# Four attention layers: two weight units take homes outside the three slots, and one output projection moves between value products

**Profile.** How to read it: one execution, slowest core, us unless ns; L and a number is a source line. 1 busy time by engine, 2 the same in 40 slices (tenths; PEclk the granted TensorE clock), 3 DMA queues, 4 the chain that set the end, 5 groups by cost and what they waited for, 6 DMA issues and landing times.

```text
span 1217.6 us, 18903 instructions
## 1 busy us (share of the span) xinstructions
PE 1146.4 (94%) x7288; PEld 791.9 (65%) x7289; DVE 640.4 (53%) x1144; ACT 535.9 (44%) x908; POOL 46.8 (4%) x14
## 2 busy tenths in 40 slices
PE   4999899999989999999999999999699999999988
PEld 4885677865768878987898788878333333333333
DVE  4307962048849777976797779777521112111111
ACT  4213672216757745783587358744122112211211
POOL 2110001300040000000000000000000000000000
PEclk9999999999999999999999999999699999999999
DMA  8000020000047244624461456246505509959994
GB/s 309 13 1 1 2 106 35 1 1 1 2 149 276 71 173 174 250 69 172 172 245 74 160 184 229 90 145 243 233 0 198 215 31 365 423 236 403 422 422 195
DMA packets 28666, 197.53 MB, mean 162 GB/s; under 512 B 3664, under 2 KB 4176, under 8 KB 4944
## 3 DMA queue, kind: packets, MB, share of 16 engines
q1 hardware_dynamic: 28624, 196.95, 41.9%
HBM read 196.42 MB, written 0.52 MB: 162 GB/s over the span
## 4 chain that ended last, share of the span: by engine, by line
PE 77%; DVE 10%; ACT 5%; issue 4%; DMA 3%; SPq 0%; DVEq 0%; ACTq 0%
PE bank L1639 14%; PE bank L79 14%; PE bank L80 13%; PE bank L81 13%; PE bank L1668 7%; PE bank L583 5%; PE bank L608 3%; DMA raw<-w_stream 3%; ACT w_hi L88 3%; PE bank L1192 2%; DVE w_lo L97 2%; PE bank L631 2%; DVE s_own L514 2%; DVE raw L514 1%; PE bank L1601 1%
## 5 line engine op out<-in xcount | busy, mean ns | idle before, releaser
L97 DVE TENSOR_TENSOR w_lo<-raw,w_hi 128x2048 fp32r<-128x2048 f32 x71 | 163.8, 2307 | 29.3 <-ACT w_hi L88 29.0
L88 ACT ACTIVATE w_hi<-raw 128x2048 fp32r<-128x2048 f32 x75 | 143.2, 1920 | 35.7 <-PE bank L81 35.3
L1639 PE MATMUL bank<-piece,xg 128*64 128x512 f32 x520 | 141.1, 595 | 0.0
L79 PE MATMUL bank<-hT_hi,w_hi 128*128 128x256 f32 x384 | 109.4, 285 | 5.6 <-DVE hT_lo L971 5.6
L80 PE MATMUL bank<-hT_lo,w_hi 128*128 128x256 f32 x384 | 108.6, 283 | 0.0
L81 PE MATMUL bank<-hT_hi,w_lo 128*128 128x256 f32 x384 | 108.6, 283 | 0.0
L1639 PE MATMUL bank<-raw,xg 128*64 128x512 f32 x328 | 100.9, 618 | 6.0 <-DMA raw<-w_stream 5.5
L1668 PE MATMUL bank<-piece,hidden_T 128*64 128x512 f32 x416 | 94.4, 595 | 0.0
L1572 DVE TENSOR_TENSOR y_lo<-bank,y_hi 128x512 fp32r<-128x512 f32 x13 | 9.0, 692 | 156.8 <-ACT y_hi L1477 156.8
L540 DVE COPY v_all<-bank 128x512 f32<-128x512 f32 x32 | 22.1, 692 | 124.9 <-PE bank L81 124.9
L1563 DVE TENSOR_TENSOR hidden<-bank,silu 128x512 f32<-128x512 f32 x26 | 18.0, 692 | 118.8 <-PE bank L1639 118.8
(11 more groups left out here) (243 smaller groups left out, 2365.1 us busy)
## 6 DMA issues: line engine op xcount, KB each, us to landing
raw<-w_stream SPq DMA_DIRECT2D x96, 1024.0 KB, 4.8
piece<-w_stream SPq DMA_DIRECT2D x72, 1024.0 KB, 13.1
raw<-ctx_t SPq DMA_DIRECT2D x8, 1024.0 KB, 7.1
rows<-layer_rows SPq DMA_DIRECT2D x4, 1280.0 KB, 6.6
raw<-w_cross SPq DMA_DIRECT2D x4, 1024.0 KB, 6.4
v_all<-mask SPq DMA_DIRECT2D x1, 1024.0 KB, 6.8
x_res<-x SPq DMA_DIRECT2D x1, 512.0 KB, 3.7
out<-x_res SPq DMA_DIRECT2D x1, 512.0 KB, 2.8
```

The lines of the kernel that those rows point to most:

```text
L79: pe.matmul(out, w_hi, m_hi, start=first, stop=False)
L88: act.activation(dst[:].rearrange("p k n -> p (k n)"), m.raw[:, s % RING, :], ACT.Copy).then_inc(m.hi_done[s % RING], 1)
L97: eng.tensor_tensor(l_[:].rearrange("p k n -> p (k n)"), m.raw[:, s % RING, :], h[:].rearrange("p k n -> p (k n)").bitcast(F32), ALU.subtr ...
L1639: last = pe.matmul(m.bank[group][strip(s), :], xg_rows(k), m.piece[2 * group + s][:, k, :], start=k == 0, stop=k == KT - 1, tile_position= ...
```

**Old kernel.**

| quantity | before |
|---|---|
| median time (lowest to highest of three) | 1218.27 us (1215.65 to 1219.12) |
| the profiled execution's own time | 1219.56 us |
| span of that execution in the profile | 1217.6 us |
| TensorE (PE) busy in matmuls | 1146.4 us, 94% |
| VectorE (DVE) busy | 640.4 us, 53% |
| ScalarE (ACT) busy | 535.9 us, 44% |
| mean granted TensorE clock | 0.982 of full |

**Task.**

```python
for i in range(L):                     # L, H, D, DH, DF = 4, 16, 512, 64, 2048
    q, k, val = jnp.split(h @ W_qkv[i], 3, axis=-1)
    kr = r @ W_r[i]
    AC = einsum('bqhd,bkhd->bhqk', q + u, k)
    BD = einsum('bqhd,khd->bhqk', q + v, kr)
    prob = softmax((AC + BD) / sqrt(DH))
    vec = einsum('bhqk,bkhd->bqhd', prob, val)
    h = layer_norm(h + vec @ W_o[i], ln1_g[i], ln1_b[i])
    ff = relu(h @ W_ff1[i] + b_ff1[i]) @ W_ff2[i] + b_ff2[i]
    h = layer_norm(ff, ln2_g[i], ln2_b[i])
```

**Modification.** Unit 11 (the second of W_ff1) gets its hi and lo in the upper halves of `ff_hi` and `ff_lo`, free once the layer's scores are done; unit 17 (the last of W_ff2) gets them in `vT_hi` and `vT_lo`, free once the output projection is done. Slot 2 therefore passes from unit 8 straight to unit 14, and from unit 14 to unit 20. The order of the splits on ScalarE and VectorE follows: 10 and 11 earlier, 14 ahead of 13, 15 and 17 after the sixth ReLU, 20 ahead of 18. The load of unit 20 goes ahead of that of unit 19. Batch 0's output projection stands on TensorE after value group 4, and two `vector_lo` stand inside batch 0's layer norm. Behind the layers, the first expert's pieces 10 and 11 are loaded last.

```diff
-def ln_scale(dve, m, step, src, t, n, meanwhile=None, turn=None):
+def ln_scale(dve, m, step, src, t, n, meanwhile=None, turn=None, behind=None):
     if meanwhile is not None:
         step.done(meanwhile())
+    if behind is not None:
+        behind()
     dve.wait_ge(m.ln_rooted, ...)
...
 def sp_layers
-        for k in range(RING, LU + RING):
+        for k in (*range(RING, LU + 1), LU + 2, LU + 1):
...
+def unit_home(m, k):
+    if k == U_FF1 + 1:
+        return [t[:, DF // P // 2:, :].rearrange("p (k a) n -> p k (a n)", a=2) for t in (m.ff_hi, m.ff_lo)]
+    if k == LU - 1:
+        return [t[:].rearrange("p (k a) n -> p k (a n)", a=2) for t in (m.vT_hi, m.vT_lo)]
+    return m.w_hi[k % RING], m.w_lo[k % RING]
+
+def home_free(m, k, i):
+    if k == LU - 1:
+        return m.wo_mm, i * B + B
+    return unit_used(m, {U_FF2: U_WO, LU + U_WQ: U_FF2}.get(k, k - RING), i)
...
 act_layers, unit(k)
-            act.wait_ge(*unit_used(m, k - RING, i))
-            split_hi(act, m, S_LAYER + k, i, LU)
+            if k == U_FF1 + 1:
+                act.wait_ge(m.sc_mm, (i + 1) * SG)
+            else:
+                act.wait_ge(*home_free(m, k, i))
+            split_hi(act, m, S_LAYER + k, i, LU, unit_home(m, k)[0])
...
         vector_hi(1)
+        unit(10)
+        unit(11)
+        vector_hi(2)
         transposed(7)
-        vector_hi(2)
         vector_hi(3)
-        unit(10)
...
         ln_root(act, m, i * 2 + 3, 0)
-        unit(11)
         normed_hi(0)
...
+        unit(14)
         unit(13)
...
-            if p in FF2_UNIT_AT:          # (1, 3, 6, 7)
-                unit(U_FF2 + FF2_UNIT_AT.index(p))
+            if p == 5:
+                unit(15)
+                unit(17)
+        unit(16)
         if final:
             return
+        unit(20)
         unit(18)
         ln_root(act, m, i * 2 + 4, 0)
         unit(19)
-        unit(20)
...
 dve_layers
         vector_lo(1)
+        unit(9)
         transposed(6)
-        vector_lo(2)
-        unit(9)
-        vector_lo(3)
         unit(10)
...
+            if b == 0:
+                vector_lo(2)
-            layer_norm(m.s_tok, b, i * 2 + 3, ROW_G1, ROW_B1, m.h1_ready)
+            layer_norm(m.s_tok, b, i * 2 + 3, ROW_G1, ROW_B1, m.h1_ready, None if b else lambda: vector_lo(3))
...
+                unit(14)
                 unit(13)
...
+            if p == 5:
+                unit(15)
+                unit(17)
+        unit(16)
...
+        unit(20)
         unit(18)
...
-            unit(19 + b)
+            if b == 0:
+                unit(19)
...
 pe_layers
-        for b in range(B):
+        def output_rows(b):
             for u in range(2):
                 w_hi, w_lo = unit(U_WO + u)
-                if u == 0:
-                    pe.wait_ge(m.vT_lo_done, i * 4 + 2 * b + 2)
+                pe.wait_ge(m.vT_lo_done, i * 4 + 2 * b + u + 1)
                 for k in range(KT):
-                    if (b, u, k) == (1, 1, KT - 1):
+                    if (b, u, k) == (1, 1, KT - 2):
                         normed_by_feature(0)
...
         for g in range(SG):
             values(g)
             if g + 2 < SG:
                 transposed(g + 2)
+            if g == 4:
+                output_rows(0)
+        output_rows(1)
...
 sp_moe
-    for k in range(3 * RING, EU):
-        first_expert(k)
-    for k in range(RING):
-        sp.wait_ge(*unit_used(m, LU - RING + k, L - 1))
+    first_expert(3 * RING)
+    for k in (2, 0, 1):
+        sp.wait_ge(*unit_used(m, U_FF2 + (k + 1) % RING, L - 1))
         first_expert(RING + 2 * k)
         first_expert(RING + 2 * k + 1)
+    sp.wait_ge(*unit_used(m, LU - 1, L - 1))
+    for k in range(3 * RING + 1, EU):
+        first_expert(k)
```

More of the change, by code:

```diff
@@ L727 @@
 FF1_TOK_ORDER = ((0, 0), (1, 0), (0, 1), (1, 1))
-FF2_UNIT_AT = (1, 3, 6, 7)
 FF1_ORDER = (4, 5, 0, 1, 2, 3, 6, 7)
@@ L966, in unit @@
         def unit(k):
-            split_lo(dve, m, S_LAYER + k, i, LU)
+            split_lo(dve, m, S_LAYER + k, i, LU, *unit_home(m, k))
         for b in range(B):
@@ L1050, in layer, with layer_norm @@
         vector_lo(1)
+        unit(9)
         transposed(6)
-        vector_lo(2)
-        unit(9)
-        vector_lo(3)
         unit(10)
-        def layer_norm(dst, t, n, g, b, sem):
+        def layer_norm(dst, t, n, g, b, sem, behind_scale=None):
             src = m.s_tok[:, t, :]
@@ L1061, in layer_norm @@
             ln_scale(dve, m, own, src, t, n, lambda: dve.scalar_tensor_tensor(
-                src, src, m.mean_var[:, t, 0:1], m.rows[:, g, :], ALU.subtract, ALU.mult))
+                src, src, m.mean_var[:, t, 0:1], m.rows[:, g, :], ALU.subtract, ALU.mult), behind=behind_scale)
             own.wait()
@@ L1090, in layer @@
                               hi.bitcast(F32), ALU.subtract).then_inc(m.ff_lo_done, 1)
-            if p in FF2_UNIT_AT:
-                unit(U_FF2 + FF2_UNIT_AT.index(p))
+            if p == 5:
+                unit(15)
+                unit(17)
+        unit(16)
         if final:
@@ L1131, in unit @@
             wait_unit(pe, m.lo_done, S_LAYER + k, i, LU)
-            return m.w_hi[k % RING], m.w_lo[k % RING]
+            return unit_home(m, k)
         for u in range(2):
@@ L1233, in pe_layers @@
         value_rows(1, 1)
[L1234 to L1237, removed]
         def normed_by_feature(b):
@@ L1259, in pe_layers @@
                     last.then_inc(m.wo_half, 1)
+        for g in range(SG):
+            values(g)
+            if g + 2 < SG:
+                transposed(g + 2)
+            if g == 4:
+                output_rows(0)
+        output_rows(1)
         def hidden_by_token(n):
```

**Predicted.** TensorE was taken to bound the layers, with only its idle time to win: four layers at 1.5 + 0.8 us give 9.2 us, three layer starts 3.15 us, in all 12.3 us, so 1206.0 us, between 1200.0 and 1213.0 us.

**Outcome.** New time over old: 0.9879, so faster.

| quantity | before | after |
|---|---|---|
| median time | 1218.69 us (6 runs, 1215.65 to 1222.38) | 1204.78 us (6 runs, 1203.33 to 1207.08) |
| ratio, with its 95% interval | | 0.9879 (0.9862 to 0.9897) |
| span of the profiled execution | 1217.6 us | 1201.3 us |
| TensorE (PE) busy in matmuls | 1146.4 us | 1140.6 us |
| mean granted TensorE clock, profiled execution | 0.982 | 0.987 |

A forecast was written before the change was run, and what follows sets the result against it.

The forecast's parts named there:

- The stop ahead of the feed-forward network: Before the feed-forward network, unit 11's earlier rounding and batch 0's earlier norm win 1.5 of 1.8 us per layer.
- The stop ahead of the second feed-forward product: Before the feed-forward network's second product, a 1.93 us rounding moves ahead of the ReLUs, winning 0.8 us per layer.
- The layer starts: At three layer starts, unit 20's subtraction moves into the second product, winning 1.05 of 1.35 us each, 3.15 us.
- The way to the other side: Two ScalarE splits hold the last value products in all four layers, costing 15.4 us: 1221.4 us; chance of slower 0.05.
- The experts' pieces: Behind the layers, expert pieces that load later are needed last, so nothing was added for them.

**Why the prediction was right, and where its terms were off.**

The forecast was 1206.0 us (1200 to 1213), faster by 12.3 us; measured were 1204.78 us, faster by 13.9 us. The main cause of the gain is the one named: TensorE stood still in three places of every layer for splits of weights that waited for a slot or stood in the way of other jobs, and its waits there fell from 7.0 + 5.6 + 3.1 to 1.8 + 2.9 us, by 11.0 us. The four layers, read from the first layer's first projection to the last norm ahead of the experts, agree: with stretches of half clock taken out they take 483.1 us before and 471.8 us after, 11.3 us less. Layer 1, which has no such stretch in either trace, takes 121.25 us before and 118.12 us after. Undoing the parts in two halves (unit 11's home with the moved projection, then unit 17's home with the order of the splits around the ReLUs) gave back 4.6 and 7.0 us, 11.6 us. That the forecast came so near has some luck in it: two terms were too large, one too small, and the clock was left out.

- **The stop ahead of the feed-forward network**, forecast at 4 x 1.5 = 6.0 us from an early rounding of unit 11 and an earlier norm of batch 0. Right mechanism, size too large: the wait fell by 5.2 us, and undoing both of its parts costs 4.6 us in the layers. The forecast left 0.3 us of the stop; 0.45 us stayed. What was off is how much earlier batch 0's norm would come. Rows of VectorE and ScalarE in layer 1, before and then after (in each the first row is the addition behind batch 0's projection, the last the end of the norm):

```profile
429.87 0.69 DVE L1071 TENSOR_TENSOR s_tok<-bank,h_tok 128x512 f32<-128x512 f32 x1 [0.37 <-PE bank L81]
...
433.05 0.75 DVE L1064 SCALAR_TENSOR_TENSOR s_tok<-s_tok,rstd,rows 128x512 f32<-128x512 f32 x1
```

```profile
427.71 0.69 DVE L1092 TENSOR_TENSOR s_tok<-bank,h_tok 128x512 f32<-128x512 f32 x1 [0.38 <-PE bank L81]
...
430.79 1.28 ACT L144 ACT_TABLE_LOAD   x1
...
433.10 0.75 DVE L1085 SCALAR_TENSOR_TENSOR s_tok<-s_tok,rstd,rows 128x512 f32<-128x512 f32 x1
```

  The projection ends some 2.5 us earlier in its layer (the addition starts 56.7 us after the layer's first projection before, 54.2 us after), but the norm ends only 0.4 us earlier (60.7 and 60.3 us), because its square root on ScalarE now waits behind the last rounding of the value products and a table load of 1.28 us. The Trainium skill's "ScalarE: Activation LUTs", section "What ACT_TABLE_LOAD costs", gives about 1283 ns for such a load, and the row agrees. The drain of about 1380 ns that the section adds to a switch is not seen here: the square root starts 0.01 us behind the load. The norm still ends under batch 1's projection, but unit 11's subtraction, 2.21 us, follows it on VectorE ahead of the split of the normed rows, and the two end behind the projection, which leaves the stop of 0.45 us.
- **Home or projection?** The home does most of the work. With unit 11 back in its slot and the projection left where the change puts it, the whole 7.0 us of waiting is back and the time is 1211.14 us. With the projection alone put back the wait is 3.0 us and the time 1207.99 us; with both put back it is 6.1 us. In the layers the home alone is worth 3.1 us and the moved projection 1.5 us on top. Moving the projection pays only with the home: without it, it costs 0.7 us in the layers.
- **The stop ahead of the second feed-forward product**, forecast at 0.8 us a layer, 3.2 us, from moving weight splits out from between the ReLUs. Right mechanism, undersized: with the splits of units 14 and 15 put back between the ReLUs the layers take 4.4 us more. The row of the waits holds only the wait at the end of the stretch; from the first product to the second layer 1 took 26.04 us before and 25.04 us after.
- **The layer starts**, forecast at 3 x 1.05 = 3.15 us, as unit 20's subtraction leaves the path ahead of the next layer's split. Right, a little too large: the wait fell by 2.7 us, 0.9 us per start, and with unit 17 and unit 20 at their old places it is 5.6 us again instead of 2.9 us, and the layers take 2.9 us more.
- **What the sum left out: the clock.** In the first trace of the kernel before the granted clock fell behind the stop ahead of the feed-forward network in layers 2, 3 and 4, at 1.7 us each. The prediction read the durations of waits alone; the chain before showed half-speed matmuls at that place, 0.43 us apart in layers 2 and 3 where layer 1 has 0.23. In a second trace it fell once. The changed kernel's trace has no fall there. What the falls are worth in the times is known only roughly. Of seven further executions of the kernel before on one chip, the three with a mean clock of 0.981 or 0.982 took 1219.6 us on average and the four with 0.985 or 0.986 took 1218.0 us. Of seven on another chip, the two with 0.982 took 1219.1 us and the five with 0.984 or 0.986 took 1218.5 us. So more falls come with some 0.6 to 1.6 us, not 5.
- **The way to the other side**, two early splits on ScalarE that hold the last value products, did not happen: in layer 1 ScalarE was done with them 3.0 us before its next job, the rounding of a value product, could start, and the waits of the value products are 0.6 us before and after.
- **The experts' pieces** that load later, counted at nothing, cost nothing that the waits show: TensorE waits 5.5 us for weights in the expert part, before and after.

Left open: 13.9 us less the 11.3 us of the layers without falls leaves 2.6 us, of which the clock may be 1.6 us or less; it is argued from the times and was not tried. The rest is within what varies outside the layers: the first layer's projection starts between 372.8 and 374.6 us in these traces, and the expert part takes 355.9 to 358.5 us, 355.9 us in the trace of the changed kernel. The same may be why the times of the single parts undone (6.4, 3.2, 3.8 and 5.7 us above the changed kernel) are larger than what they cost in the layers.

**What to carry to other kernels.**

A weight that is prepared on the fly and waits for a ring slot can be prepared early into any buffer that is dead at that time, even if only one unit in eighteen needs it; here one such home was worth 3.1 us by itself and 5.3 us with its consumer moved earlier. That move helped by 1.5 us with the home and cost 0.7 us without it, so undo each part alone, and both together, before crediting either. Read the stops from the consumer's waits and check the clock behind each stop, since a stop can cost more than its length: here 1.7 us more, in some executions.

**What the runs showed of the hardware.**

The same stop of TensorE does not always have the same price. It is 1.75 us long in all four layers of the kernel before, and the matmuls behind it ran partly at half clock (1.2 instead of 2.4 GHz, a granted clock of 0.50 from 560 to 562 us) in three of four layers of one trace and in one of four of another, at 1.7 us each. In the run with unit 11 back in its slot, with a stop of the same length (1.74 us in layer 2) behind a shorter run of projection matmuls, it fell in none, nor did it behind four stops of 1.5 us that followed the projection of both batches. In the layers each fall followed a stop of 1.75 us; what decides whether it comes was not tried. The Trainium skill's "TensorE: Matmul & The Clock Gate", section "What's actually happening", says that the clock has two levels, set by how busy TensorE has lately been, and that at a kernel's start the place of the change varies from run to run. The traces agree on the two levels (0.50 and 1.00); here it was the fall behind a stop that varied from one trace of the same kernel to the other.
